# A four-layer graph kernel: network, norm and split in one stage by groups of four tiles; sums, logit weights and supports in other stages

## The edit

The norm and the split go into `mlp`: per group of four tiles the moments follow the addition, and the split of one group stands among the next group's layers. The last layer's bias becomes a product of a row of ones with the bias row. The weights are loaded and turned ahead of the first group. `logit_weights` goes into `first_factors`, behind the first turned rows; the sum of the adjacency matrix and its transpose goes to `reproject`, one tile of it behind each tile's products (two at tiles 4 and 8), and so do the row scales from it. In `reproject` the first rows are loaded ahead of the weights. `quantized_support` and the second layer's `spread_into` become one stage, in which a pair's norm and support follow one pair behind the spreading. Cut to its core:

```diff
@@ mlp @@
-def mlp(nc, sem, dims, ins, keep, dram, xs, A8, rinv, rinv_z):
+def mlp(nc, sem, dims, ins, keep, dram, xs, A8, rinv, rinv_z, hi, lo, x_to):
...
+            for n in raw:
+                sp.dma_start(raw[n], ins[n].rearrange("(r p) c -> p r c", p=P)).then_inc(mw_in, 16)
             for b in range(2):
                 sp.dma_start(enc[:, b], enc_v[b]).then_inc(enc_got[b], 16)
...
+            for i in range(NCH):
+                for t in range(CH * i + CH + 2, min(CH * i + 2 * CH + 2, NT)):
+                    enc_load(t)
+                sp.wait_ge(fin, CH * i + CH)
+                sp.dma_start(group(x_to.rearrange("(t p) d -> p t d", p=P), i), group(xs, i)).then_inc(x_out[i], 16)
...
+            def embed(i, between=None):
                 for j in range(CH):
-                    t, b = CH * i + j, j % 2
-                    own.at(5 * t)
...
-                                                   op1=ALU.add).then_inc(o_ready, 1)
+                    normalize(CH * i + j)
+                    if j:
+                        unit(CH * i + j - 1)
+                    if j == 0 and between is not None:
+                        between()
+                unit(CH * i + CH - 1)
...
+                for t in range(CH * i, CH * i + CH):
                     dve.wait_ge(l4_mm, t + 1)
-                    nc.vector.tensor_tensor(plus[:, b], f_ps[b][:], b4[:], ALU.add).then_inc(fin, 1)
-                    dve.wait_ge(fin, t + 3)
-                    nc.vector.tensor_tensor(xs[:, t, :], xs[:, t, :], plus[:, b], ALU.add)
-            nc.vector.tensor_scalar(rinv[:], keep["deg"][:], 1.0, None, ALU.add).then_inc(counted, 1)
+                    v.tensor_tensor(xs[:, t, :], xs[:, t, :], f_ps[t % 2][:], ALU.add).then_inc(fin, 1)
+                    dve.wait_ge(fin, t + 1)
+                    own_x.did(v.bn_stats(stats[:, t, :], xs[:, t, :]))
+                own_x.settle()
+                for t in range(CH * i, CH * i + CH):
+                    own_x.did(v.bn_aggr(mv[:, t, :], stats[:, t, :]))
+                own_x.settle()
+                v.tensor_scalar(group(var, i), group(mv, i)[:, :, 1], LN_EPS, None, ALU.add).then_inc(var_ready, 1)
...
+            def low_parts(i):
+                for t in range(CH * i, CH * i + CH):
+                    dve.wait_ge(hi_done, t + 1)
+                    v.tensor_tensor(lo[:, t, :], x32[:, t % CH], hi[:, t, :], ALU.subtract).then_inc(lo_done, 1)
...
+                v.tensor_copy(wT[n][:, c, bass.ts(r, P)], tr_ps[k % 2][:, 0, :]).then_inc(wt_ev, 1)
+            embed(0)
+            for i in range(NCH):
+                if i + 1 < NCH:
+                    embed(i + 1, None if i == 0 else lambda: scales(i - 1))
+                elif i:
+                    scales(i - 1)
+                if i:
+                    low_parts(i - 1)
+                if i == 0:
+                    dve.wait_ge(mx_in, 16)
                 finish(i)
-            finish(NCH - 1)
+            scales(NCH - 1)
+            low_parts(NCH - 1)
...
+            def split(t):
+                act.wait_ge(scaled, t // CH + 1)
+                if t >= CH:
+                    act.wait_ge(lo_done, t - CH + 1)
+                if t % CH == 0:
+                    act.wait_ge(x_out[t // CH], 16)
+                nc.scalar.activation(x32[:, t % CH], xs[:, t, :], ACT.Relu, bias=nmr[:, t:t + 1],
+                                     scale=rstd[:, t:t + 1]).then_inc(x32_ready, 1)
+                act.wait_ge(x32_ready, t + 1)
+                nc.scalar.activation(hi[:, t, :], x32[:, t % CH], ACT.Copy).then_inc(hi_done, 1)
...
+                if i:
+                    for t in range(CH * i - CH, CH * i):
+                        split(t)
...
+                for t in range(CH * i, CH * i + CH):
+                    if t >= 2:
+                        pe.wait_ge(fin, t - 1)
+                    nc.tensor.matmul(f_ps[t % 2][:], one[:], b4[:], start=True, stop=False)
                     for k in range(F3 // P):
-                        last = nc.tensor.matmul(f_ps[j % 2][:], o3T[:, k, bass.ts(j, P)], wT["L0_gnn_W4"][:, k, :],
-                                                start=(k == 0), stop=(k == F3 // P - 1))
+                        last = nc.tensor.matmul(f_ps[t % 2][:], o3T[:, k, bass.ts(t % CH, P)], wT["L0_gnn_W4"][:, k, :],
+                                                start=False, stop=(k == F3 // P - 1))
...
@@ norm_split and logit_weights are removed; first_factors @@
-            def symmetric(i, tiles):
-                for t in (CH * i + j for j in tiles):
-                    dve.wait_ge(sym_in[t % SLOTS], 16 * (t // SLOTS) + 16)
...
             join(0)
+            dve.wait_ge(lw_tr, 1)
+            nc.vector.tensor_copy(w1T[:], w1T_ps[:]).then_inc(lw_ev, 1)
+            dve.wait_ge(lw_mm, 1)
+            for k in range(2):
+                nc.vector.tensor_copy(Wq[:, :, k * A:(k + 1) * A], wq_ps[:]).then_inc(lw_out, 1)
             for i in range(NCH):
-                symmetric(i, (0, 1))
-                low_parts(i)
                 if i + 1 < NCH:
                     join(i + 1)
-                symmetric(i, (2, 3))
-            nc.vector.tensor_scalar(sums[:], sums[:], 0.5, 1.0, ALU.mult, ALU.add).then_inc(half_deg, 1)
-            dve.wait_ge(rooted, 1)
...
+                low_parts(i)
...
             pe.wait_ge(lw_in, 64)
             for c in range(DT):
-                last = nc.tensor.transpose(t_ps[:, c, :], w1[:, c, :], keep["ident"][:])
+                last = nc.tensor.transpose(w1T_ps[:, c, :], w1[:, c, :], ident[:])
             last.then_inc(lw_tr, 1)
             pe.wait_ge(lw_ev, 1)
             for c in range(DT):
-                last = nc.tensor.matmul(o_ps[:, c, :], w1T[:, c, :], w2[:], start=True, stop=True)
+                last = nc.tensor.matmul(wq_ps[:, c, :], w1T[:, c, :], w2[:], start=True, stop=True)
             last.then_inc(lw_mm, 1)
-        @block.vector
-        def _(dve):
...
-                nc.vector.tensor_copy(keep["Wq"][:, :, k * A:(k + 1) * A], o_ps[:]).then_inc(lw_out, 1)
+            pe.wait_ge(lw_out, 2)
+            factors(0)
+            with pe.Fori(1, NCH) as i:
+                turn(i)
+                factors(i)
...
@@ reproject @@
-            sp.dma_start(wqk32, w_qk).then_inc(qk_in, 16)
             load(0)
+            sp.wait_ge(w_in[0], 16)
             load(1)
...
+            pool.dma_start(wqk32, w_qk).then_inc(qk_in, 16)
...
+                if i == 0:
+                    pool.wait_ge(rows_in[0], 64)
...
+            pool.wait_ge(w_low, NW)
+            sym_load(0)
+            sym_load(1)
+            for t in range(NT):
+                pool.wait_ge(doubled, t + 1)
+                pool.dma_start(to[:, t, :], M[:, t % 2]).then_inc(sym_out[t % 2], 16)
+                if t + 2 < NT:
+                    sym_load(t + 2)
...
+            def symmetric(t):
+                b = t % 2
+                dve.wait_ge(sym_in[b], 16 * (t // 2) + 16)
+                if t >= 2:
+                    dve.wait_ge(sym_out[b], 16 * (t // 2))
+                nc.vector.scalar_tensor_tensor(out=M[:, b], in0=sym_rows[:, b], scalar=1.0, in1=A8[:, t, :], op0=ALU.mult,
+                                               op1=ALU.add, accum_out=sums[:, t:t + 1], saturate=False).then_inc(added, 1)
+                dve.wait_ge(added, t + 1)
+                diagonal = M[:, b, bass.ts(t, P)]
+                nc.vector.scalar_tensor_tensor(out=diagonal, in0=keep["ident16"][:], scalar=2.0, in1=diagonal, op0=ALU.mult,
+                                               op1=ALU.add, saturate=False).then_inc(doubled, 1)
...
+                for n in range(sum(sym_at[:t]), sum(sym_at[:t + 1])):
+                    symmetric(n)
+                if t == NT - 2:
+                    row_scales_of_sums()
...
@@ quantized_support becomes spread_support, which also does the second spreading @@
+            for c in range(NCH + 1):
+                for j in range(CH):
+                    if c < NCH:
+                        spread(CH * c + j)
+                    if c:
+                        for t in tiles(c - 1):
+                            (product if j else turn)(t)
...
+            for c in range(NCH + 1):
+                if c:
+                    for t in tiles(c - 1):
+                        turned(t)
+                    for t in tiles(c - 1):
+                        supports(t)
+                if c < NCH:
+                    levels(c)
...
+            for c in range(NCH + 1):
+                if c < NCH:
+                    for t in tiles(c):
+                        add(t)
+                    v.tensor_scalar(group(var, c), group(mv, c)[:, :, 1], LN_EPS, None, ALU.add).then_inc(var_ready, 1)
+                if c:
+                    for t in tiles(c - 1):
+                        support(t)
+                if c < NCH:
+                    scales(c)
+                    for t in tiles(c):
+                        quantise(t)
...
@@ build @@
```

(143 more changed lines are left out.)

449 lines of the change are left out of this document (174 added, 275 removed).

## The program it belongs to

```python
enc = jnp.transpose(elu(att @ Wh), (1, 0, 2)).reshape(N, -1)          # layer 0, after its attention
out = relu(enc @ W1.T + b1); out = relu(out @ W2.T + b2)
x = x + (relu(out @ W3.T + b3) @ W4.T + b4)
h = jnp.maximum(_layernorm(x), 0.0)
Q, K = Xa @ W1, Xa @ W3; logits = Q @ W2 @ K.T                        # layer 1, twice; Xa = h the first time
Xf = R @ Xf; Xa = A @ Xa; Z = Z + (Xf @ U1s[s] + Xa @ U2s[s])
adj = (A + A.T) * 0.5 + eye; dinv = adj.sum(1) ** -0.5                # layer 2
y = (Coefficient2 @ (dinv[:, None] * adj * dinv[None, :])) @ h        # Coefficient2 is layer 2's matrix argument: adj
support = relu(act_quant(h) @ weight_quant(W)); support_q = act_quant(support)   # layer 3
x = x + adj @ support_q                                               # with its scales
```

## The kernel as it stood

| what | value |
|---|---|
| median of 3 runs | 2758.75 us (2755.28 to 2761.65) |
| the profiled execution's own time | 2759.07 us |
| its span in the trace | 2757.2 us |
| PE busy | 1909.8 us (69%) |
| VectorE (DVE) busy | 1741.7 us (63%) |
| ScalarE (ACT) busy | 1144.5 us (42%) |
| GpSimd (POOL) busy | 120.6 us (4%) |

### Its profile

The page is one execution under the profiler, slowest core; times in us unless marked ns, Lnnn a source line. Parts: engine busy times, 40 slices in busy tenths (PEclk is TensorE's granted clock), DMA queues, the critical chain, the costliest instruction groups (busy, mean ns, idle before and its releaser), DMA issues. The chain is left out here.

```text
span 2757.2 us, 34115 instructions
## 1 busy us (share of the span) xinstructions
PE 1909.8 (69%) x12112; PEld 1160.4 (42%) x12112; DVE 1741.7 (63%) x4047; ACT 1144.5 (42%) x1410; POOL 120.6 (4%) x138
## 2 busy tenths in 40 slices
PE   2968888883736789988499874381907270399948
PEld 1648887882313334444244353240505130144423
DVE  4558999884647688861211179999999936721151
ACT  1558898973542235443222152553617130310040
POOL 0000000000000121110000010000000003000000
PEclk9989999995977899999799987695958685699959
DMA  5610101103114100000421212010100006000001
GB/s 183 251 47 24 27 23 34 31 12 119 31 62 172 39 24 24 20 22 18 142 72 66 69 18 45 4 24 0 20 6 16 10 12 256 16 0 1 0 0 61
DMA packets 90493, 137.98 MB, mean 50 GB/s; under 512 B 28664, under 2 KB 58232, under 8 KB 86648
## 3 DMA queue, kind: packets, MB, share of 16 engines
q1 hardware_dynamic: 78688, 122.26, 13.1%
q0 software_dynamic: 7232, 12.59, 2.2%
q10 hardware_dynamic: 4448, 1.57, 0.3%
HBM read 85.41 MB, written 50.99 MB: 49 GB/s over the span
## 5 line engine op out<-in xcount | busy, mean ns | idle before, releaser
L575 PE MATMUL acc<-VB,A 128*128 x2048 | 376.9, 254 | 75.3 <-DVE off L542 73.3
L575 PE MATMUL acc<-VB,off 128*128 x2048 | 375.2, 255 | 0.0
L450 ACT ACTIVATE step<-A,d_step 128x1024 bf16<-128x1024 f32 x256 | 274.9, 1141 | 36.8 <-DVE A L540 35.8
L1268 PE MATMUL xo_ps_s<-xs,yT_hi_s 128*128 128x512 f16 x1024 | 234.2, 388 | 19.0 <-ACT xo_s L1354 12.6
L575 PEld LDWEIGHTS acc<-VB,A 128*128 128x128 bf16 x2048 | 207.1, 101 | 92.3 <-issue 54.0
L1260 PE MATMUL ytr_s<-id_s,y_hi_s 128*128 128x128 f16 x512 | 40.5, 242 | 284.5 <-ACT y_hi_s L1338 284.5
L575 PEld LDWEIGHTS acc<-VB,off 128*128 128x128 bf16 x2048 | 203.5, 99 | 2.9
L1566 DVE SCALAR_TENSOR_TENSOR work_s<-AT,mid_i_s 128x2048 f16<-128x2048 f32 x84 | 192.9, 2346 | 0.0
L1098 PE MATMUL o_ps_l<-n_x,M 128*128 128x512 f16 x512 | 113.6, 386 | 105.7 <-ACTq L1104 105.7
L540 DVE TENSOR_TENSOR A<-step,AT 128x2048 bf16<-128x2048 bf16 x128 | 156.0, 1219 | 31.4 <-ACT step L450 31.4
L1268 PEld LDWEIGHTS xo_ps_s<-xs,yT_hi_s 128*128 128x128 f16 x1024 | 100.9, 100 | 142.9 <-ACT xo_s L1354 15.4
(11 more groups left out here) (384 smaller groups left out, 3573.3 us busy)
## 6 DMA issues: line engine op xcount, KB each, us to landing
adj_rows<-in_adj SPq DMA_DIRECT2D x16, 1024.0 KB, 5.4
adj<-adj_rows SPq DMA_DIRECT2D x16, 512.0 KB, 2.9
A<-s_rows SPq DMA_DIRECT2D x8, 1024.0 KB, 7.0
sym_rows<-adj SPq DMA_DIRECT2D x16, 512.0 KB, 4.5
enc<-num SPq DMA_DIRECT2D x16, 260.0 KB, 4.5
enc_in<-enc SPq DMA_DIRECT2D x16, 260.0 KB, 2.7
A<-in_x SPq DMA_DIRECT2D x1, 4096.0 KB, 16.2
xs<-in_x SPq DMA_DIRECT2D x1, 4096.0 KB, 16.8
```

Source lines behind the costliest of these rows:

```text
L450: nc.scalar.activation(step[:, k % 2, e, :], s_bc[:, b, half * HALF:(half + 1) * HALF], ACT.Sigmoid, bias=keep["d_step"][:, bass.ds(h * NT ...
L575: return nc.tensor.matmul(acc[j][:, g, :], (on, off)[g][:, (2 * i + k) % SLOTS, e, bass.ts(j, P)], VB[:, h % 2, 4 * i + 2 * k + e, g].rear ...
L1268: nc.tensor.matmul(o_ps[:], yT_hi[:, t % 2, k, :], x[:, k, :], start=(k == 0 and s == 0), stop=False)
```

## Measured

The edit saved 3.8% of the run time.

The kernel after the change takes 2654.08 us (median of 4 runs, 2653.22 to 2654.96); the one before takes 2759.2 us (4 runs, 2755.28 to 2761.65). The ratio is 0.962, with a 95% interval from 0.9604 to 0.9637: 105 us less. The profiled execution took 2654.13 us, with a span of 2652.3.

The account below looks back on a forecast made before the run. It took each touched stretch to be bound by dependent chains between stages, not by one full engine. Savings of 22 + 25 + 8 + 44 = 99 us gave 2661 us, range 2632 to 2700.

Parts of the forecast that it names:

- Supports under the second spreading: Last part: supports' products cost PE about 18 us, a few stalls and a tail of 11, instead of 77: 44 off.
- Sums out of the factors' stage and the logit weights inside it: Factors' stage: sums leave VectorE, PE's chain sets about 60 us with the weights inside; their old stage goes: 25 us off.
- The sums at nearly no price in the reprojection: Reprojection: the sums' additions land in VectorE's gaps there, at nearly no price.
- Rows ahead of the weights: Reprojection's start: PE's first transposes waited 26.9 us for rows that now go ahead of the weights: 8 us off.
- Layers, norm and split in one stage: First part: 50 us of stages vanish; groups stretch about 3 us each, 11 remain behind, earlier transposes return 8: 22 off.
- The slower story: Merged in-order queues wait on one another in a circle, each group takes twice its time: about 2790 us; chance 0.04 slower.

## Looking back

### Why the prediction was right, and where it missed

The prediction was 2661 us, from terms that add up to 99 us off; the kernel came to 2654.08, 105 off (ratio 0.962, 0.9604 to 0.9637). The main cause of the gain is overlap: the supports of the last graph layer, a stage of dependent short steps in which no engine was full, now run under a spreading that keeps PE busy for 132 of 140 us. With the supports put back behind the second spreading, alone, the kernel took 2701.95 us, 47.9 more. The second cause is that the sums of the adjacency matrix with its transpose have left a stage where PE waited for VectorE: with the sums put back into the factors' stage, alone, it took 2678.69, 24.6 more. With the layers apart from the norm and split again it took 2669.0, 14.9 more.

- **Supports under the second spreading, 44 us forecast: 50 measured.** The mechanism held. The pair of stages took 190.5 us and takes 140.4, with PE busy for 132 of them at a granted clock of 0.96; before, PE worked for 37 of the supports' 77 us at 0.52. The tail was put at 11 us and is 14.7, of which PE works for some 6; the few stalls that were allowed for within the spreading did not appear, since PE waits for the supports only at the end. About a third of the gain is PE's own products at a higher clock: with the stages apart PE is busy for 150 us, 38 of them at a granted clock of 0.53, and merged for 132.
- **Sums out of the factors' stage and the logit weights inside it, 25 us forecast: 32 measured.** The direction was right and the size too small: PE's chain was to set about 60 us, a figure that was not worked out from rows, and the stage takes 50.3, at 10.6 us a group. With the sums and the weights in it the stage takes 78.0 us. VectorE is then busy for 41 us more (59.3 instead of 18.3), and of these the stage pays 27.7: in 11.1 us of PE's waits for rows that VectorE makes behind the sums, in an end that is 9.1 us longer, and in 9.6 us more for PE's own products, at a granted clock of 0.76 instead of 0.94. Part of the 27.7 us is the order of the loads in that run, where the first sum waits 6.1 us for its rows. About 4.5 us fall to the weights' lost stage, by difference only.
- **The sums at nearly no price in the reprojection: held.** With them the stage takes 247.0 us, without them 246.5, and PE has no wait for VectorE there behind the first tiles.
- **Rows ahead of the weights, 8 us forecast: 7 in the stage, but only part of it by the order.** PE's wait did fall from 26.9 to 18.9 us. With the weights put first again the stage lost 3.7 us, not 7. The first tile's last products then come 7.6 us later, of which half is made good by later tiles. The other 3.4 us of the stage's gain were not traced to a cause.
- **Layers, norm and split in one stage, 22 us forecast: 13 measured.** This is the term that failed. The start (13.6 us earlier, 8 forecast) and the end (10.6 us behind the last addition instead of 36.9) came out well, the end nearly as put (11); but the four groups were to stretch by about 3 us each and stretched by 28 in all, 7 each. The forecast did not fit itself here: it priced the 16 bias products at 15 us, nearly 4 a group, and yet put the whole stretch at 3 a group, which leaves nothing for the in-order queues that it named. What ends the waits in a group is not one thing. The bias product takes 1.05 us a tile, 4.2 a group; leaving it out shortened the last layer by 4.8 us in the first group, but in the second by under one, because PE then waits 3.08 us for VectorE's addition. ScalarE's chain (statistics, root with a table load, scales on VectorE, exponential with a table load) holds the first layer's outputs back by 4.7 us in two groups; moving its exponential behind those outputs left the time at 2655.89 us, with the wait broken into 0.78, 3.15 and 1.66 us. The third piece is TensorE's clock: in the third group it was granted 0.50, the lower of its two levels (1.2 GHz), for 26 us, and the group took 44.2 us. In two other kernels with the same layers' code it took 34.8 and 34.6, and the four groups 127.0 and 127.4 us instead of 135.3; a third such kernel had two groups at the lower clock (44.1 and 41.0 us). So about 8 of the 16 us by which the stretch exceeded the forecast are the clock, and the other 8 are there without it. With the third group at the higher clock the merging is worth some 20 us (223.5 us for the front part with the supports put back, 243.6 with the layers apart), near the 22 of the forecast.
- **Not forecast:** 2.3 us in the stretch from the second sharpening to the end of the first spreading, and 1 us in the output. They were not followed.
- **The slower story** (queues that wait on one another in a circle, 2790 us) did not come about: the longest group took 44.2 us where that story needed twice the 28 of before.

The sum was close because misses cancelled: 9 us too much for the layers against 7 and 6 too little for the factors and the supports. That 99 came out near 105 is to that extent luck. What stays open is why the clock fell in the third group in some kernels and not in others, what the logit weights' stage is worth when put back alone, and where 17.3 us go when the bias product is left out, beyond the 7 to 8 that the layers' stage shows for it.

ScalarE's chain changes its table twice in a group, to the root's and back to the exponential's. The Trainium skill, "ScalarE: Activation LUTs", section "What ACT_TABLE_LOAD costs", puts a change of table set at about 1.28 us for the load and 1.38 us for a drain, 2.66 us in all. The trace agrees with the load: 1.28 us. It shows no drain on top: the load begins at 733.79 us, directly behind an exponential, and the root at 735.09, 1.30 us later. Here the measurement decides, and two loads cost a group about 2.6 us of ScalarE, not 5.3.

On the bias product, the Trainium skill, "TensorE: Matmul & The Clock Gate", section "Why this matters for your kernels", says that a single product with 32 rows of contraction takes as long as one with 128. No run here has a product with 32 rows; for a single row the trace shows the like, 1.05 us beside 0.99 for a product with 128.

### What to carry to other kernels

A stage in which every engine is idle for half the time is worth merging under a neighbour that fills one engine, and what can be won is the old stage less the work that it adds to the full engine and less a tail of one unit's chain (here the 80 us behind the spreading became 30: some 15 of products among the spreading's, and 15 of tail). Merging into a stage that is itself a chain across engines wins less: each in-order queue that gains steps delays the chain, and taking away one such delay uncovers the next, as both attempts on the layers showed. Work that is merely wide, such as the sums on VectorE, belongs where its engine has gaps that nobody waits for; the profile tells by who waits for that engine, not by how busy it is.

### What the runs showed of the hardware

The granted clock of identical code differed between kernels. The changed kernel and the one with the supports put back run the same third group, and PE had waited the same 4.7 us before it in both. The stretch in the changed kernel (start:end, length, busy time per engine with instructions, granted clock, DMA share, GB/s):

```profile
735.00:770.00 35.00, 28.75 (x36) 8.72 (x34) 16.68 (x38) 20.86 (x26) 0.00 (x0) 0.61 0.03 8
```

The products behind the wait and the same stretch in the kernel with the supports put back:

```profile
745.42 3.63 PE L893 MATMUL m_ps<-o1T,TL_gnn_W 128*128 128x512 f32 x4 [4.71 <-ACT o1T L837]
749.84 1.98 PE L898 MATMUL m_ps<-o2T,TL_gnn_W 128*128 128x512 f32 x4 [0.78 <-ACT o2T L841]
```

```profile
735.00:770.00 35.00, 26.91 (x66) 10.62 (x65) 19.27 (x47) 27.01 (x34) 0.00 (x0) 0.95 0.14 46
```

Both start slowly behind the wait (3.78 and 3.63 us for four records), but one is back at full speed within a layer, and the other stays at the lower level until the last tile of the last layer: a clock of 0.61 against 0.95 over the same 35 us. Such a difference moved a stretch of unchanged code by up to 14 us (the layers' stage took from 173.1 to 187.3 us in four kernels that differ only elsewhere). It is also why single differences under some 7 us between these kernels are read here from the stage's own stretch, and not from the whole time.
